# Projecting the keys of a cross attention inside the scan stage before it, with the scan's weights held for one direction and reloaded for each unit

**Profile.** How to read it: one execution, slowest core, us unless ns; L and a number is a source line. 1 busy time by engine, 2 the same in 40 slices (tenths; PEclk the granted TensorE clock), 3 DMA queues, 4 the chain that set the end, 5 groups by cost and what they waited for, 6 DMA issues and landing times. The chain is left out here.

```text
span 2691.6 us, 49570 instructions
## 1 busy us (share of the span) xinstructions
PE 2293.0 (85%) x19682; PEld 1564.5 (58%) x19682; DVE 1748.8 (65%) x3198; ACT 1396.1 (52%) x2450; POOL 1152.2 (43%) x612
## 2 busy tenths in 40 slices
PE   5778878778786689999997799999978887788899
PEld 2445545555455534545454598999945554577557
DVE  3899999999999666787877541111236657466533
ACT  4677677676775257676765421111246666233331
POOL 2899989989999624343333202222220000200030
PEclk8988889889787699999998899999989999899999
DMA  5031130230312064443445225555320000200030
GB/s 217 2 133 66 64 139 9 118 127 17 125 72 102 25 177 80 87 93 75 88 81 119 69 106 193 183 187 178 108 76 1 1 1 1 87 17 2 1 112 32
DMA packets 125829, 226.79 MB, mean 84 GB/s; under 512 B 7616, under 2 KB 97216, under 8 KB 109472
## 3 DMA queue, kind: packets, MB, share of 16 engines
q1 hardware_dynamic: 121856, 213.39, 25.2%
q0 software_dynamic: 3744, 10.23, 1.1%
HBM read 201.18 MB, written 22.41 MB: 83 GB/s over the span
## 5 line engine op out<-in xcount | busy, mean ns | idle before, releaser
L213 POOL TENSOR_TENSOR m_h<-m_h,m_bc 128x1024 f32<-128x1024 f32 x256 | 608.7, 2398 | 66.4 <-DVE m_h L560 66.4
L560 DVE TENSOR_TENSOR_SCAN m_h<-m_da,m_h 128x1024 f32<-128x1024 f32 x256 | 577.2, 2273 | 29.8 <-ACT m_da L431 29.8
L431 ACT ACTIVATE m_da<-x_rows,m_a_neg 128x511 f32<-128x511 f32 x512 | 331.5, 680 | 186.9 <-DVE m_h L560 183.7
L290 PE MATMUL m_psy<-m_ident,m_h 128*128 128x128 f32 x2048 | 310.5, 306 | 67.9 <-POOL m_h L213 67.5
L290 PEld LDWEIGHTS m_psy<-m_ident,m_h 128*128 128x128 f32 x2048 | 271.4, 159 | 160.7 <-POOL m_h L213 90.2
L979 POOL TENSOR_SCALAR c_pr<-c_pr,c_share 128x512 f32<-128x512 f32 x128 | 200.4, 1565 | 366.2 <-DVE c_share L1261 366.2
L547 DVE TENSOR_TENSOR m_h<-m_dtx,m_bc 128x1024 f32<-128x1024 f32 x192 | 230.7, 1202 | 7.4 <-PE m_psy L290 4.1
L232 PE MATMUL m_rot<-early_ctx,early_w 128*128 128x512 f32 x240 | 146.9, 744 | 83.8 <-ACT m_gz L407 61.7
L1144 ACT ACTIVATE c_pr<-c_pr,c_low 128x512 f32<-128x512 f32 x256 | 180.9, 707 | 2.9 <-DVE c_low L1253 2.7
L1150 ACT ACTIVATE c_pr<-c_pr,c_share 128x512 f32<-128x512 f32 x128 | 92.3, 721 | 167.3 <-DVE c_share L1261 166.8
L1025 PE MATMUL c_psS<-c_kT,c_qT 64*128 64x512 f32 x512 | 151.2, 668 | 30.8 <-DVE c_low L1253 26.8
(11 more groups left out here) (400 smaller groups left out, 4056.9 us busy)
## 6 DMA issues: line engine op xcount, KB each, us to landing
m_bc<-bc_dram SPq DMA_DIRECT2D x32, 2048.0 KB, 8.4
e_up<-in_up SPq DMA_DIRECT2D x39, 1024.0 KB, 4.9
c_vr<-v_dram SPq DMA_DIRECT2D x128, 256.0 KB, 4.9
v_dram<-c_stage SPq DMA_DIRECT2D x32, 256.0 KB, 2.2
e_down<-in_down SPq DMA_DIRECT2D x8, 1024.0 KB, 11.4
e_down<-y_dram SPq DMA_DIRECT2D x8, 512.0 KB, 7.7
h_w<-in_w SPq DMA_DIRECT2D x2, 2048.0 KB, 13.7
early_w<-in_in_w SPq DMA_DIRECT2D x2, 1024.0 KB, 8.4
```

Of the source, the lines that this page charges most:

```text
L213: pool.tensor_tensor(hq, hq, bc[:, 1, NP * s:NP * (s + 1), :], ALU.mult).then_inc(p_ready, 1)
L290: mm = pe.matmul(bank[:, t * P:(t + 1) * P], h[:, n % HB, e, t * P:(t + 1) * P], ident[:], start=False, stop=(s == NG - 1 and e == NP - 1) ...
L431: ins = act.activation(da[:, n % 2, e, at:at + L - 1], dt[:, u, j, at:at + L - 1], ACT.Exp, scale=a_neg[:, u, j, NP * s + e:NP * s + e + 1])
L560: dve.tensor_tensor_scan(flat, decay, flat, 0.0, ALU.mult, ALU.add).then_inc(scanned, 1)
```

**Old kernel.**

| what | value |
|---|---|
| time, median of 3 runs | 2695.16 us (2692.63 to 2695.63) |
| profiled execution | 2693.42 us, span 2691.6 us |
| busy share of the span | TensorE 85%, VectorE 65%, ScalarE 52%, GpSimd 43% |
| stretch 160 to 250 us (scan stage) | VectorE 87.60 of 90 us, GpSimd 83.83, TensorE 75.54, ScalarE 62.73 |
| stretch 1100 to 1200 us (cross attention) | TensorE 94.44 of 100 us, VectorE 82.96, ScalarE 69.15, GpSimd 36.26 |
| stretch 1300 to 1400 us (cross attention) | TensorE 95.15 of 100 us, VectorE 76.55, ScalarE 71.29, GpSimd 40.45 |

**Task.**

```python
def _mamba(x, ...):                       # once forward, once on the flipped rows
    xi, z = split(x @ in_proj_w.T)        # 256 -> 2 x 512
    xc = silu(conv_b + depthwise_conv4(xi))
    dbl = xc @ x_proj_w.T                 # dt rank 16, B 16, C 16
    dt = softplus(dbl[..., :16] @ dt_proj_w.T + dt_proj_b)
    h = exp(dt * A) * h + dt * xc * B     # scan over 512 steps, 512 x 16 states
    y = ((h * C).sum(-1) + xc * D) * silu(z)
    return y @ out_proj_w.T
x = layernorm(x + layernorm(mamba_fwd(x) + flip(mamba_bwd(flip(x)))))

def cross_attention(v=ctx, k=ctx, q=x):   # 16 heads of 64
    kh = einsum('bld,hde->hble', k, w_k)  # the keys: 256 -> 1024
    vh = einsum('bld,hde->hble', v, w_v)
    qh = einsum('bld,hde->hble', q, w_q)
    attn = softmax(where(mask, -inf, qh @ kh.T / 8))
    return layer_norm(concat_heads(attn @ vh) @ w_o + b_o + k)
```

**Modification.** The 32 key projections (4 batches x 8 blocks of 128 channels) leave the cross attention. In the scan stage TensorE makes four of them in the last four slots of each unit (in the last unit in slots 16 to 19); ScalarE copies them from `rot` to one of two buffers in the first four slots of the next unit (in the last unit in slots 20 to 23), and the queue of SyncE stores them to DRAM. The cross attention fetches them from there, one block at a time. The scan stage keeps `in_w`, `taps` and `out_w` of one direction only and loads them anew for each unit; the freed half of the array holds `wk`. The Silu of the gates moves from the last slot of a unit to slot 8 of the next one, and the weights `wq` are loaded into the place of `wk` at the end of the scan stage. The other lines of the diff drop the index of the direction and renumber the waits.

```diff
@@ -36,16 +36,20 @@
...
         xT = nxt.ctx
-        in_w = nxt.w
+        in_w = nxt.w[:, 0]
+        wk = nxt.w[:, 1]
         xp_w = sb("xp_w", [P, 2, NJ, DBL])
         dt_w = sb("dt_w", [DBL, DI])
-        out_w = sb("out_w", [P, 2, NJ, D])
+        out_w = sb("out_w", [P, NJ, D])
         ident = sb("ident", [P, P])
-        taps = sb("taps", [P, 2, NJ, 4, P])
+        taps = sb("taps", [P, NJ, 4, P])
+        k_ctx = sb("k_ctx", [P, KD, L])
+        k_out = sb("k_out", [P, 2, L])
         small = sb("small", [P, 2, NJ, 3])
...
@@ -124,6 +135,8 @@
                     number("dt", i + 1, j)
                 for m in range(NJ):
                     number("in", i + 1, NJ + m)
+            for m in range(4):
+                number("k", 4 * i + m)
         for g in range(2):
...
         with nc.Block() as block:
             @block.sync
             def _(sp):
-                sp.dma_start(in_w[:, 0], d["in_w"][:, 0]).then_inc(w_loaded[0], 16)
+                def load_in(i, half):
+                    if i >= 1:
+                        if i == 1 and half == 0:
+                            sp.wait_ge(first_full, NJ)
+                        else:
+                            sp.wait_ge(rot_full, numbers["in", i - 1, NJ * half + NJ - 1] + 1)
+                    cols = slice(DI * half, DI * (half + 1))
+                    sp.dma_start(in_w[:, :, cols], d["in_w"][:, i % 2, :, cols]).then_inc(in_loaded[half], 16)
+
+                def load_taps(i):
+                    if i == 1:
+                        sp.wait_ge(first_full, 2 * NJ)
+                    elif i >= 2:
+                        sp.wait_ge(rot_full, numbers["conv", i - 1, NJ - 1] + 1)
+                    sp.dma_start(taps[:], d["taps"][:, i % 2]).then_inc(taps_loaded, 16)
+
+                def load_out(i):
+                    if i >= 1:
+                        sp.wait_ge(rot_full, numbers["out", i - 1, 1] + 1)
+                    sp.dma_start(out_w[:], d["out_w"][:, i % 2]).then_inc(out_loaded, 16)
+
+                def load_k_ctx(b):
+                    if b >= 1:
+                        sp.wait_ge(rot_full, numbers["k", NM * b - 1] + 1)
+                    sp.dma_start(k_ctx[:], d["ctxT"][:, :, b * L:(b + 1) * L]).then_inc(k_ctx_loaded, 16)
+
+                def store_k(n):
+                    sp.wait_ge(k_kept, n + 1)
+                    sp.dma_start(k_dram[n // NM, n % NM], k_out[:, n % 2]).then_inc(k_stored[n % 2], 16)
+
+                load_in(0, 0)
                 sp.dma_start(xT[:], d["xT"][:, :, 0:L]).then_inc(x_loaded, 16)
-                for dst, name in ((taps, "taps"), (small, "small"), (ident, "ident"), (xp_w, "xp_w"),
-                                  (a_neg, "a_log")):
-                    sp.dma_start(dst[:], d[name]).then_inc(w_loaded[1], 16)
+                load_taps(0)
+                for dst, name in ((small, "small"), (ident, "ident"), (xp_w, "xp_w"), (a_neg, "a_log")):
+                    sp.dma_start(dst[:], d[name]).then_inc(w_loaded, 16)
                 for u in range(2):
-                    sp.dma_start(dt_w[DT_AT[u]], d["dt_w"][:, u]).then_inc(w_loaded[1], 16)
-                sp.dma_start(in_w[:, 1], d["in_w"][:, 1]).then_inc(w_loaded[2], 16)
-                sp.dma_start(out_w[:], d["out_w"]).then_inc(w_loaded[2], 16)
+                    sp.dma_start(dt_w[DT_AT[u]], d["dt_w"][:, u]).then_inc(w_loaded, 16)
+                load_in(0, 1)
+                load_in(1, 0)
+                load_taps(1)
+
+                def load_x(b):
+                    sp.wait_ge(rot_full, numbers["in", 2 * b - 1, 2 * NJ - 1] + 1)
+                    sp.dma_start(xT[:], d["xT"][:, :, b * L:(b + 1) * L]).then_inc(x_loaded, 16)
...
@@ -160,20 +208,39 @@
                     sp.dma_start(yo_dram.rearrange("(b t p) c -> b p t c", p=P, t=LT)[b], ys[:]).then_inc(ys_stored, 16)
                 for i in range(NU):
+                    if i >= 2:
+                        for m in range(4):
+                            store_k(4 * (i - 2) + m)
+                    if i >= 1 and i + 1 < NU:
+                        load_in(i + 1, 0)
+                        load_taps(i + 1)
+                    if i >= 2:
+                        load_out(i - 1)
                     if i >= 3 and i % 2 == 1:
+                        load_k_ctx((i - 1) // 2)
                         store_y((i - 3) // 2)
                     store_bc(i)
                     load_bc(i, 0)
                     load_bc(i, 1)
                     if i % 2 == 1 and i + 1 < NU:
-
-                        sp.wait_ge(rot_full, numbers["in", i, 2 * NJ - 1] + 1)
-                        sp.dma_start(xT[:], d["xT"][:, :, (i + 1) // 2 * L:((i + 1) // 2 + 1) * L]).then_inc(x_loaded, 16)
+                        load_x((i + 1) // 2)
                     load_bc(i, 2)
                     load_bc(i, 3)
-                sp.wait_ge(rot_full, numbers["in", NU - 1, 2 * NJ - 1] + 1)
+                    if i == 0:
+                        load_out(0)
+                        sp.dma_start(wk, d["wk"]).then_inc(wk_loaded, 16)
+                        load_k_ctx(0)
+                    if i + 1 < NU:
+                        load_in(i + 1, 1)
+                for m in range(4):
+                    store_k(4 * (NU - 2) + m)
+                load_out(NU - 1)
+                for m in range(4):
+                    store_k(4 * (NU - 1) + m)
                 nxt.load(sp, d)
                 store_y(NB - 1)
+                for s in range(2):
+                    sp.wait_ge(k_stored[s], 16 * NB * NM // 2)
                 sp.wait_ge(ys_stored, 16 * NB)
...
@@ -292,6 +359,15 @@
                                            skip_group_check=True)
                     mm.then_inc(summed, 1)
+                def k_proj(n):
+                    b, m = divmod(n, NM)
+                    pe.wait_ge(wk_loaded, 16)
+                    pe.wait_ge(k_ctx_loaded, 16 * (b + 1))
+                    pe.wait_ge(rot_free, numbers["k", n])
+                    for k in range(KD):
+                        mm = pe.matmul(rot[:], wk[:, k, m * P:(m + 1) * P], k_ctx[:, k, :], start=(k == 0), stop=(k == KD - 1))
+                    mm.then_inc(rot_full, 1)
+
...
@@ -336,6 +413,10 @@
                                 dt_proj(i + 1, q - 19)
                             elif 24 <= q < 28:
                                 in_proj(i + 1, q - 20)
+                        if i + 1 < NU and q >= 28:
+                            k_proj(4 * i + q - 28)
+                        if i == NU - 1 and 16 <= q < 20:
+                            k_proj(4 * i + q - 16)
                         if i >= 1 and 12 <= q < 16:
...
@@ -418,6 +499,14 @@
                     act.copy(ys[:, 2 * g:2 * g + 2, :], rot[:].rearrange("p (t c) -> p t c", t=2)).then_inc(ys_first, 1)
                     act.wait_ge(ys_first, 2 * (i // 2) + g + 1)
                     act.nop().then_inc(rot_free, 1)
+
+                def keep_k(n):
+                    act.wait_ge(rot_full, numbers["k", n] + 1)
+                    if n >= 2:
+                        act.wait_ge(k_stored[n % 2], 16 * (n // 2))
+                    act.copy(k_out[:, n % 2], rot[:]).then_inc(rot_free, 1)
+                    act.wait_ge(rot_free, numbers["k", n] + 1)
+                    act.nop().then_inc(k_kept, 1)
...
@@ -482,8 +571,12 @@
                             first_log(1)
                         if i == 0 and NJ <= q < 2 * NJ:
                             keep_gate(0, q - NJ)
-                        if i == 0 and q == 2 * NJ:
-                            silu_gate(0)
+                        if i >= 1 and q < 4:
+                            keep_k(4 * (i - 1) + q)
+                        if i == NU - 1 and 20 <= q < 24:
+                            keep_k(4 * i + q - 20)
+                        if q == 2 * NJ:
+                            silu_gate(i)
                         if q % NG == 6 and NJ * i + q // NG + 1 < NU * NJ:
                             keep_product(NJ * i + q // NG + 1)
                         if i + 1 < NU:
@@ -505,8 +598,6 @@
                                 exp_negative(i + 1, (q - 26) // 2)
                             if q == 28:
                                 softplus_log(i + 1)
-                            if q == QN - 1:
-                                silu_gate(i + 1)
                         if i % 2 == 1 and q in (17, 19):
...
@@ -752,11 +843,11 @@
     def load(self, sp, d):
         sp.dma_start(self.ctx[:], d["ctxT"][:, :, 0:L]).then_inc(self.ctx_loaded, 16)
-        sp.dma_start(self.w[:, 0], d["wk"]).then_inc(self.wk_loaded, 16)
         sp.dma_start(self.w[:, 1], d["wv"]).then_inc(self.wv_loaded, 16)
-
-
-def cross_attention_stage(nc, d, x, xT, yo_dram, v_dram, ahead):
+        sp.dma_start(self.w[:, 0], d["wq"]).then_inc(self.wq_loaded, 16)
+
+
+def cross_attention_stage(nc, d, x, xT, yo_dram, k_dram, v_dram, ahead):
...
@@ -776,8 +867,7 @@
             return used[-1]
         ident = sb("ident", [P, P])
```

(100 more changed lines are left out.)

**Forecast.** The prediction took TensorE to bound the cross attention and VectorE the scan stage. Its terms summed as 2695 - 42 + 5 - 17 + 36 + 2 - 2 = 2677 us, with 8 chances in 10 for 2648 to 2704 us.

**After the run.** The edit cost 1.4% of the run time.

The changed kernel is slower: 2733.04 us (median of 4 runs, 2723.84 to 2737.26) against 2693.89 us of the kernel before beside it; the ratio is 1.0142, with a 95% interval of 1.0114 to 1.017. The profiled execution took 2737.26 us, with a span of 2735.2 us.

The account below looks back on a forecast made before the run.

Parts of the forecast that it names:

- the Silu's place: Scan stage, unit boundaries: Silu in slot 8 saves about 2.5 us at each of seven boundaries, 17 us gained.
- the wait for the key stores: Scan stage: a unit's third key copy waits for the first block's store; some 5 us in seven units, 36 us lost.
- the gain in the cross attention: Cross attention loop: key projections leave TensorE's path, VectorE can't follow all the way; 42 us gained.
- Further work of the scan stage: Scan stage: the further matmuls and copies fit into idle slots, at a cost of 2 us.
- The small terms: Cross attention's start, 5 us lost to stores queued behind keys; shorter first loads, perhaps 2 us gained.
- The keys ahead of the values' stores: Cross attention's start: value stores queue behind 2 MB of keys, not 1 MB of query weights; about 5 us lost.
- The shorter first loads: Start of the kernel: shorter first loads give back perhaps 2 us.
- The other side: Strongest slower case: store wait reaches 9 us per unit, VectorE holds cross attention's gain to 30 us; about 2716 us.

Follow-up runs that it names:

- three further forms: Changed kernel with four key buffers, 2660.84 us; that with the Silu back in the last slot, 2692.4; changed kernel with key stores from ScalarE's queue, 2681.71.

**Why the prediction was wrong.**

The prediction was a gain of 18 us, to 2677 us, with a range of 2648 to 2704 us, from these terms: 42 us gained in the loop of the cross attention, 17 us by the Silu's place, 36 us lost to the wait for the key stores, and small ones. The change cost 39 us (2733.04 against 2693.89 us).

**The main cause of the loss is the wait of ScalarE for the store of a key block, with two buffers for four blocks.** At each of seven boundaries between units the third copy waited about 8.4 us (58.9 us in all) until the first 256 KB store had landed, issued behind a 2 MB broadcast and a 512 KB reload of weights. With four buffers and nothing else changed the kernel took 2660.84 us instead of 2733.04, and the last scan started 64.9 us earlier, though the stores still took 8.7 us to land. The wait itself was foreseen, at 9 us per boundary, its price was not: the prediction counted some 5 us of it in each of seven units, 36 us, and the runs showed about 65 us. The stall of the scan right behind the wait was sized nearly right: 3.03 to 7.21 us at the seven boundaries, 40.8 us in all. What was left out is what hangs on the same copy: TensorE's next projection waits 7.66 us for the one bank that the copy frees, its state sums wait behind it, and the inflow multiplications, which need the buffers that these sums free, waited 18.0 us in all instead of 6.6; and the engines do not have their lead back at once: 11 and 22 us behind the stall of one boundary the scan still waits 0.79 and 0.43 us. TensorE also comes out of the wait at half clock: granted 0.50 at that boundary, where it had stood still for 7.7 us, and its next projection takes 3.75 us in place of 1.95 at each of the seven. No run separates the clock's share from that of the wait. The waits of VectorE that went away with four buffers are 58.8 - 10.7 = 48.1 us on decay tiles and 18.0 - 6.6 = 11.4 us on sums, 59.5 of the 65 us.

**The second miss is the gain in the cross attention: 42 us forecast, 8.8 us measured from first to last row maximum (541.3 to 532.5 us).** In the traces of three further forms with the same cross attention the loop took 525.3, 528.3 and 529.5 us, so the change is worth some 9 to 16 us there, and the profiled execution of the changed kernel shows the least of it. The prediction read a bound from TensorE's 94 to 95% and took most of the projections' 66.8 us as gained, with a discount for VectorE's idle share. But the projections filled gaps that the order of work leaves anyhow. A score matmul needs one of three banks, and these are freed by VectorE's row maxima; with the projection gone TensorE waits 0.94 us there, and a pair of units goes from 8.0 to 7.1 us. Over the loop the scores' waits for row maxima grew from 26.8 to 60.5 us. That it is the banks and VectorE's row maxima that hold the scores is read from the traces; no run gave the scores more banks. TensorE's work did not shrink by what was taken out either. The loop in both kernels (us, busy us and instructions of each engine, granted clock of TensorE, DMA share, GB/s), first the kernel before:

```profile
966.00:1507.90 541.90, 484.54 (x8885) 253.40 (x8885) 414.96 (x1210) 366.36 (x794) 206.61 (x130) 0.97 0.44 94
...
1013.70:1546.80 533.10, 439.95 (x8764) 240.33 (x8764) 413.83 (x1210) 350.86 (x764) 206.24 (x130) 0.95 0.50 108
```

Projections of 61.3 us are gone, but TensorE's busy time (the first number behind the length) falls by 44.6 us: its other matmuls, the same in number and shape, take about 14 us more in sum, under a mean granted clock of 0.95 in place of 0.97. How much of the 14 us is the clock's was not measured.

The fetches of the keys are not shown to be a part of the miss: without those of batches 1 to 3 the loop was 528.2 us, within what it took with them. One gap belongs to the profiled execution alone: between two transpositions of the third batch 5.0 us became 9.9, which no other trace has at this place. There one of the runs of matmuls with values is broken for 3.48 us by a wait that the trace gives as "issue", that is, for nothing it records:

```profile
1372.31 1.86 PE L1134 MATMUL c_psO<-c_pT,c_vr 32*64 32x128 f32 x111
...
1377.65 0.54 PE L1134 MATMUL c_psO<-c_pT,c_vr 32*64 32x128 f32 x17 [3.48 <-issue]
```

Such waits stand in the kernel before too (5.4 us of them in the value matmuls of its loop, 8.5 us after), so they are not shown to come from the change. What held them stays open.

**The Silu's place: right.** Forecast 17 us; the move alone, made in the kernel before, let the last scan start 18.5 us earlier and brought 22 us (2673.36 against 2695.49). Beside the key copies it is worth more: putting it back cost 31.6 us with four buffers; why it costs more there is not shown.

**Further work of the scan stage: right in kind.** The prediction gave 2 us to the added matmuls and copies. With four buffers the last scan starts within 0.3 us of that of a kernel that has the Silu moved but no key projection in the scan stage.

**The small terms were too large.** The keys ahead of the values' stores at the start of the cross attention were to cost 5 us; from last scan to first row maximum it was 1.6 us (57.3 against 55.7). The shorter first loads were to give 2 us; the first scan started at 50.9 us against 50.3.

**The other side.** The case named as the strongest way to a slower kernel, 9 us per unit and a gain of 30 us in the cross attention, came out at 2716 us. Its first half happened, at 9.3 us per unit (65 / 7); the second half was still too kind by 14 to 21 us, and the measured time lies beyond it and beyond the range.

The marks do not close wholly: from the last row maximum to the end the profiled execution after took 4.7 us more, 1189.0 against 1184.3 us. It was also the slowest of the four timed ones, 4 us above their median. With four buffers this stretch was 1185.7 us. No cause for it in the change was found.

**What to carry to other kernels.**

When a copy waits for a store, price not the store's length when its queue is empty but the bytes that are issued ahead of it: here 256 KB took 2.0 us at best and 12.4 us at worst, and two more buffers turned a kernel that was 39 us slower than the one before into one that was 37 us faster (2660.84 against 2698.25 beside it). A stall on an engine that frees a shared bank is to be followed to each engine that stands behind the bank, and to the slots in which they catch up: here a stall of the scan of 40.8 us in sum became a loss of 65. And a busy share of 95% doesn't make each piece of work on that engine worth its length: take the piece out of the timeline of one period, and see which wait then ends last.

**What the runs showed of the hardware.**

Two transfer queues of one core are not independent: stores of 256 KB that were alone in ScalarE's queue took 5.7 us in the median and up to 10.5 us, while 2 MB broadcasts ran in SyncE's queue, against 2.0 us at the least; at one such place all 16 transfer engines were busy all the time (share 1.00). A table load of ScalarE took 1.283 us each time, and a Silu of 1.92 us between two of them is 4.5 us for which no decay tile can be made; what that cost VectorE hung on the slot: 18 to 22 us in the last one of a unit against slot 8. After TensorE had waited 7.66 us for a bank, its granted clock was 0.50, and the next four matmuls took 3.75 us in place of 1.95; behind all seven such waits, of 5.45 to 9.10 us, they took as long.
